# Expert blocks of four, two or one tile in a fixed series, in place of blocks of two

## The edit

A block is now four tiles, two or one. The series of block sizes is fixed at build time: 12 blocks of four, 23 of two, 17 of one, so 52 blocks and 111 tiles, and never two single blocks in a row. On the chip each expert's tiles are dealt out to blocks of four first, then of two, then of one, by a table for each kind. The raw weights are loaded in two pieces (gate and up; down), rings and semaphores go by tile, `split_plan` lays down in which tile each weight part is split, and the first two weight loads no longer wait for the first gather. The arithmetic of a tile is as before.

```diff
-ROWS_B = 2 * P
-BLOCKS = (T * TOPK + E * (ROWS_B - 1)) // ROWS_B
-TILES = 2 * BLOCKS
+SLOTS = T // P
+TILES = (T * TOPK + E * (P - 1)) // P
+QUADS = (T * TOPK // P - 3 * E) // 4
+DOUBLES = (TILES - 4 * QUADS - E) // 2
+SINGLES = TILES - 4 * QUADS - 2 * DOUBLES
...
+def spread():
+
+    left = {4: QUADS, 2: DOUBLES, 1: SINGLES}
+    order = [1]
+    for g in range(QUADS):
+        ones = (g + 1) * (SINGLES - 1) // QUADS - g * (SINGLES - 1) // QUADS
+        twos = (g + 1) * DOUBLES // QUADS - g * DOUBLES // QUADS
+        order += [4] + ([1] if ones else []) + [2] * (twos > 0) + [1] * (ones > 1) + [2] * (twos - 1)
...
-ID_RING = 8
+ID_RING, AHEAD = 12, 4
...
+def split_plan():
+
+    plan = {t: [] for t in range(TILES)}
+    for b in range(1, BLOCKS):
+        f, n, after_one = FIRST[b - 1], SIZE[b - 1], b >= 2 and SIZE[b - 2] == 1
+        early = (4 if n == 1 or not after_one else 2 if n == 2 else 1)
+        for i in range(NP):
+            if i < GU_PARTS:
+                plan[f if i < early else f + 1].append((b, i))
+            else:
+                plan[f + 2 if after_one and n == 4 else f + 1].append((b, i))
+    return plan
...
+            for kind, (size, lo, hi) in enumerate(KINDS):
+                if size > 1:
+                    then_table(nc.vector.tensor_copy(free_int[:], free_of[:]))
+                    then_table(nc.vector.tensor_scalar(whole_int[:], free_int[:], size // 2, None, ALU.arith_shift_right))
+                    then_table(nc.vector.tensor_copy(blocks[:, kind, :], whole_int[:]))
+                else:
+                    then_table(nc.vector.tensor_tensor(blocks[:, kind, :], free_of[:], forced[:], ALU.add))
+                then_table(nc.vector.tensor_tensor_scan(ends[:, kind, 1:E + 1], ones_row[:], blocks[:, kind, :], 0.0,
+                                                        ALU.mult, ALU.add))
+                if size > 1:
+                    then_table(nc.vector.tensor_scalar(ends[:, kind, 1:E + 1], ends[:, kind, 1:E + 1], float(hi - lo), None,
+                                                       ALU.min))
+                    then_table(nc.vector.tensor_tensor(taken[:, kind, :], ends[:, kind, 1:E + 1], ends[:, kind, 0:E],
+                                                       ALU.subtract))
...
-            fetch_ids(0, 0)
-            fetch_ids(1, 1)
-            fetch_ids(2, 2)
-            sp.wait_ge(h_landed[0], 32)
-            load(1, 1)
-            load(2, 2)
...
+            for b in range(AHEAD):
+                fetch_ids(b)
+            for b in range(1, 3):
+                load_down(b, load_gate_up(b))
...
+                if b and b + 2 < BLOCKS:
+                    sp.wait_ge(w_lo_done, (b - 1) * NP + GU_PARTS)
+                    e = load_gate_up(b + 2)
                     sp.wait_ge(w_lo_done, b * NP)
-                    load(b + 2, k + 2)
-            blocks(step)
...
+                    load_down(b + 2, e)
...
-            def step(b, k):
-                if b:
-                    scatter(2 * b - 2)
-                if inside(b, 2, BLOCKS):
-                    gather(b + 2, k + 2)
-                if b:
-                    scatter(2 * b - 1)
-            blocks(step)
...
+            for t in range(4):
+                gather(t)
+            for t in range(TILES):
                 if t >= 2:
...
+                    scatter(t - 2)
+                if t + 4 < TILES:
+                    gather(t + 4)
```

More of the change, by code:

```diff
@@ L863 @@
 F16 = mybir.dt.float16
-ROWS_B = 2 * P
-BLOCKS = (T * TOPK + E * (ROWS_B - 1)) // ROWS_B
-TILES = 2 * BLOCKS
+SLOTS = T // P
[3 more added lines that the diff above has]
+SINGLES = TILES - 4 * QUADS - 2 * DOUBLES
+assert SINGLES >= E + 1 and QUADS <= -(-(T * TOPK // P - 1 - 3 * E) // 4)
+KINDS = ((4, 0, QUADS), (2, QUADS, QUADS + DOUBLES), (1, QUADS + DOUBLES, QUADS + DOUBLES + SINGLES))
+BLOCKS = KINDS[-1][2]
+def spread():
[5 more added lines that the diff above has]
+        order += [4] + ([1] if ones else []) + [2] * (twos > 0) + [1] * (ones > 1) + [2] * (twos - 1)
+    assert all(order.count(n) == left[n] for n in left) and all(a + b > 2 for a, b in zip(order, order[1:]))
+    return order
+SIZE = spread()
+FIRST = [sum(SIZE[:b]) for b in range(BLOCKS + 1)]
+BLOCK_OF = [b for b in range(BLOCKS) for _ in range(SIZE[b])]
+ENTRY = [next(lo for n, lo, hi in KINDS if n == SIZE[b]) + SIZE[:b].count(SIZE[b]) for b in range(BLOCKS)]
 GU = KC * 2 * F
@@ L883 @@
 FOLD_FROM = TILES - 6
-ID_RING = 8
+ID_RING, AHEAD = 12, 4
+NP = len(W_PARTS)
+def split_plan():
[9 more added lines that the diff above has]
+    return plan
+SPLITS_AT = split_plan()
+assert [q for t in range(TILES) for q in SPLITS_AT[t]] == [(b, i) for b in range(1, BLOCKS) for i in range(NP)]
 def stage_project(nc, x_dram, w_landed, w_proj, w_gate, wexp_dram, rows, ident, ln_consts, h_dram, acc_dram, list_dram, w_raw0,
@@ L942, in stage_project @@
         ones_row = sb("c_ones_row", [P, E], F32)
-        over = sb("t_over", [P, E, 8], F32)
-        blocks = sb("t_blocks", [P, E], F32)
-        ends = sb("t_ends", [P, E + 1], F32)
+        over = sb("t_over", [P, E, SLOTS], F32)
+        tiles_of = sb("t_tiles_of", [P, E], F32)
+        blocks = sb("t_blocks", [P, 3, E], F32)
+        taken = sb("t_taken", [P, 2, E], F32)
+        forced = sb("t_forced", [P, E], F32)
+        free_of = sb("t_free_of", [P, E], F32)
+        free_int = sb("t_free_int", [P, E], I32)
+        whole_int = sb("t_whole_int", [P, E], I32)
+        ends = sb("t_ends", [P, 3, E + 1], F32)
+        skip_cols = sb("t_skip_cols", [P, 3, E], F32)
         past = sb("t_past", [P, BLOCKS, E + 1], F32)
-        first_col = sb("t_first_col", [P, E], F32)
+        first_col = sb("t_first_col", [P, 3, E], F32)
         col_part = sb("t_col_part", [P, BLOCKS, E], F32)
@@ L1023, in _ @@
                            allow_small_or_imprecise_dtypes=True).then_inc(made, 1)
-            nc.gpsimd.iota(full_rows[:], pattern=[[ROWS_B, 8]], base=0, channel_multiplier=0,
+            nc.gpsimd.iota(full_rows[:], pattern=[[P, SLOTS]], base=0, channel_multiplier=0,
                            allow_small_or_imprecise_dtypes=True).then_inc(made, 1)
[L1026 to L1029, removed]
+            for size, lo, hi in KINDS:
+                nc.gpsimd.iota(block_iota[:, lo:hi], pattern=[[1, hi - lo]], base=0, channel_multiplier=0,
+                               allow_small_or_imprecise_dtypes=True).then_inc(made, 1)
+                nc.gpsimd.iota(block_cols[:, lo:hi], pattern=[[size, hi - lo]], base=0, channel_multiplier=0,
+                               allow_small_or_imprecise_dtypes=True).then_inc(made, 1)
             nc.gpsimd.iota(expert_cols[:], pattern=[[SLOTS, E]], base=-NO_SLOT, channel_multiplier=0,
@@ L1253, in _ @@
             dve.wait_ge(counted, 1)
[L1254 to L1258, removed]
+            then_table(nc.vector.tensor_tensor(over[:], rank_ps[:, 0:E].unsqueeze(2).to_broadcast([P, E, SLOTS]),
+                                               full_rows[:].unsqueeze(1).to_broadcast([P, E, SLOTS]), ALU.is_gt))
@@ new lines, in _ @@
+            then_table(nc.vector.reduce_sum(tiles_of[:], over[:], AX_X))
+            then_table(nc.vector.tensor_scalar(tiles_of[:, 0:1], tiles_of[:, 0:1], 1.0, None, ALU.max))
+            then_table(nc.vector.tensor_tensor(free_of[:], tiles_of[:], forced[:], ALU.subtract))
+            for kind, (size, lo, hi) in enumerate(KINDS):
[12 more added lines that the diff above has]
+                                                       ALU.subtract))
+                    then_table(nc.vector.scalar_tensor_tensor(skip_cols[:, kind + 1, :], taken[:, kind, :], float(size),
+                                                              skip_cols[:, kind, :], ALU.mult, ALU.add))
+                    then_table(nc.vector.scalar_tensor_tensor(free_of[:], taken[:, kind, :], float(-size), free_of[:],
+                                                              ALU.mult, ALU.add))
@@ L1262, in _ @@
             nc.vector.scalar_tensor_tensor(ids[:, 0:NO_SLOT], found, -1.0, empty[:], ALU.add, ALU.add).then_inc(ids_made, 1)
-            then_table(nc.vector.tensor_tensor(past[:], ends[:].unsqueeze(1).to_broadcast([P, BLOCKS, E + 1]),
-                                               block_iota[:].unsqueeze(2).to_broadcast([P, BLOCKS, E + 1]), ALU.is_gt))
+            for kind, (size, lo, hi) in enumerate(KINDS):
+                then_table(nc.vector.tensor_tensor(past[:, lo:hi, :],
+                                                   ends[:, kind:kind + 1, :].to_broadcast([P, hi - lo, E + 1]),
+                                                   block_iota[:, lo:hi].unsqueeze(2).to_broadcast([P, hi - lo, E + 1]),
+                                                   ALU.is_gt))
+                then_table(nc.vector.scalar_tensor_tensor(first_col[:, kind, :], ends[:, kind, 0:E], float(-size),
+                                                          expert_cols[:], ALU.mult, ALU.add))
```

(222 more changed lines are left out.)

102 lines of the change are left out of this document (50 added, 52 removed).

## The program it belongs to

```python
x = x + layernorm(attention(layernorm(x)))
h = layernorm(x)
scores = softmax(h @ gate_w.T)              # 2048 x 16
topk_w, topk_idx = top_k(scores, 6)
cw = zeros(T, 16); cw[t, topk_idx] += topk_w
for e in range(16):
    g, u = h @ w_gate[e].T, h @ w_up[e].T   # 512 -> 352
    y = y + cw[:, e:e+1] * (silu(g) * u @ w_down[e].T)
x = x + layernorm(y)
```

## Where the time went without the edit

| | before |
|---|---|
| median of 3 runs | 1956.6 us (1954.84 to 1957.95) |
| profiled execution, its own time | 1956.04 us |
| its span in the profile | 1954.3 us |
| TensorE (PE) busy | 1777.4 us, 91% |
| VectorE (DVE) busy | 1287.7 us, 66% |
| ScalarE (ACT) busy | 1129.1 us, 58% |
| GpSimd (POOL) busy | 1010.1 us, 52% |
| mean granted TensorE clock | 0.948 |

### One profiled run, no edit

The page is one execution under the profiler, slowest core; times in us unless marked ns, Lnnn a source line. Parts: engine busy times, 40 slices in busy tenths (PEclk is TensorE's granted clock), DMA queues, the critical chain, the costliest instruction groups (busy, mean ns, idle before and its releaser), DMA issues. The chain is left out here.

```text
span 1954.3 us, 32569 instructions
## 1 busy us (share of the span) xinstructions
PE 1777.4 (91%) x10021; PEld 1491.7 (76%) x10021; DVE 1287.7 (66%) x2462; ACT 1129.1 (58%) x1687; POOL 1010.1 (52%) x785
## 2 busy tenths in 40 slices
PE   6998999999999999988753999999999999999990
PEld 6975666666766766756643999999999999999990
DVE  5424777777777777776986666666656666666654
ACT  2211677877777788761212666666666666666652
POOL 2300677888878888864431434444444444344334
PEclk9997799999999999998776999999999999999995
DMA  7564122111132111117203888888888888888878
GB/s 221 176 181 132 44 68 63 43 43 43 43 73 57 43 43 43 45 60 287 56 29 128 263 239 243 255 235 255 250 233 259 245 237 260 238 244 252 238 220 190
DMA packets 102191, 306.80 MB, mean 157 GB/s; under 512 B 21312, under 2 KB 39104, under 8 KB 90816
## 3 DMA queue, kind: packets, MB, share of 16 engines
q1 hardware_dynamic: 71664, 234.10, 36.8%
q0 software_dynamic: 30416, 71.30, 16.9%
HBM read 220.68 MB, written 67.64 MB: 148 GB/s over the span
## 5 line engine op out<-in xcount | busy, mean ns | idle before, releaser
L584 POOL TENSOR_TENSOR prob_lo<-prob,prob_hi 128x1024 fp32r<-128x1024 f32 x217 | 465.6, 2166 | 139.6 <-DVE prob_hi L664 137.5
L636 DVE TENSOR_REDUCE part_max<-a_mp 128x1 f32<-128x512 f32 (+3 forms) x640 | 380.4, 610 | 111.3 <-PE a_mp L730 53.3
L1493 POOL DMA_INDIRECT acc_rows<-m_y_out,m_row_ids x126 | 201.0, 1595 | 328.0 <-ACT m_y_out L1559 285.4
L620 ACT ACTIVATE prob<-a_sp 128x1024 f32<-128x1024 f32 x320 | 295.5, 930 | 106.2 <-PE a_sp L787 77.8
L1630 DVE TENSOR_TENSOR m_w_lo<-m_w_raw,m_w_hi 128x704 fp32r<-128x704 f32 x434 | 331.0, 799 | 2.4 <-ACT m_w_hi L1570 2.4
L1570 ACT ACTIVATE m_w_hi<-m_w_raw 128x704 fp32r<-128x704 f32 x434 | 278.5, 713 | 2.4 <-DMA m_w_raw<-wexp 2.4
L1616 DVE TENSOR_TENSOR m_at_lo<-m_at_ps,m_at_hi 128x384 fp32r<-128x384 f32 x126 | 70.3, 558 | 308.0 <-ACT m_at_hi L1551 304.5
L1485 POOL DMA_INDIRECT gathered<-h_rows,m_row_ids x126 | 159.5, 1266 | 213.4 <-DVE m_share L1610 146.2
L607 ACT ACTIVATE prob_hi<-prob 128x1024 fp32r<-128x1024 f32 x216 | 203.6, 943 | 6.9
L1559 ACT ACTIVATE m_y_out<-m_yp,m_share 128x512 f32<-128x512 f32 x126 | 87.1, 691 | 168.4 <-PE m_yp L85 168.4
L85 PE MATMUL m_up<-m_w_hi,m_ht_hi 128*128 128x352 f32 x504 | 173.3, 344 | 0.0
(11 more groups left out here) (217 smaller groups left out, 4066.6 us busy)
## 6 DMA issues: line engine op xcount, KB each, us to landing
m_w_raw<-wexp SPq DMA_DIRECT2D x63, 2176.0 KB, 10.7
qk_parts<-rows SPq DMA_DIRECT2D x64, 256.0 KB, 3.0
multi<-qk_parts SPq DMA_DIRECT2D x48, 256.0 KB, 4.6
acc_rows<-p_zeros SPq DMA_DIRECT2D x2, 4352.0 KB, 26.1
v_head<-v_all SPq DMA_DIRECT2D x16, 520.0 KB, 3.1
k_stack<-qk_parts SPq DMA_DIRECT2D x24, 256.0 KB, 4.0
q_stack<-qk_parts SPq DMA_DIRECT2D x24, 256.0 KB, 6.2
rows<-x SPq DMA_DIRECT2D x16, 256.0 KB, 3.7
```

Source lines behind the costliest of these rows:

```text
L584: nc.gpsimd.tensor_tensor(prob_lo[:, t % RING, :, c0:NB], prob[:, t % RING, :, c0:NB], f32(prob_hi[:, t % RING, :, c0:NB]), ALU.subtract). ...
L620: nc.scalar.activation(prob[:, t % RING, :, c0:NB], sp_[:, t % 2, :, c0:NB], ACT.Exp, scale=SCALE).then_inc(prob_ready, 1)
L636: nc.vector.reduce_max(part_max[:, qb, kb:kb + 1], mp[:, n % 2, 0:width], AX_X).then_inc(piece_done, 1)
L1493: nc.gpsimd.indirect_dma_start(acc_dram[sum_of(t)], bass.IndirectOffsetOnAxis(ap=row_ids[:, t // 2 % ID_RING, t % 2:t % 2 + 1], axis=0), y ...
```

## On the chip

The edit saved 3.5% of the run time.

| | before | after |
|---|---|---|
| median | 1956.96 us (1954.84 to 1957.95) | 1888.26 us (1886.19 to 1889.34) |
| ratio | | 0.9649 (95%: 0.9632 to 0.9666) |
| profiled execution, its own time | 1956.04 us | 1889.34 us |
| its span | 1954.3 us | 1887.6 us |
| TensorE busy | 1777.4 us, 91% | 1685.2 us, 89% |

The change takes 68.7 us off, 3.5%. It is faster as forecast, but 15 tiles at 6.68 us each would have been 100.2 us; 31.5 us were given back.

What follows compares the result with a forecast made beforehand. TensorE was taken to bound the expert stage: 15 tiles less give 100 us, and 13 us come back (waits 5, tables 6, start 2). 1956.6 - 100 + 13 = about 1870 us; predicted 1869 us, range 1853 to 1893.

Steps and rivals of the forecast that it cites:

- 15 tiles at 6.68 us each: Expert stage, TensorE: the change removes 15 tiles of 6.68 us from the bounding path, 100.2 us.
- The weight loads and splits that fell away with the tiles: Expert stage: the 11 weight loads and their splits removed lie beside the path and give nothing of their own.
- the waits for VectorE: Expert stage: few waits expected from weight-part splits, with 37% of VectorE's time free; 5 us given back in all.
- The tiles with five parts: Expert stage: some tiles hold five weight parts instead of four, each taking VectorE up to 0.92 us; within the 5 us.
- The strongest way to the other side: Expert stage: 10.7 us loads don't hide, or clock about 0.88; all 100 us lost, about 1965 us; slower 0.03.
- two neighbouring blocks have three tiles or more: Expert stage: at least three tiles, 20 us, with loads given out two blocks ahead; argued against 10.7 us loads not hiding.
- The tables: Routing tables: about 25 more small VectorE operations in a chain, 0.25 us each, 6 us given back.
- The start: Start of the expert stage: second expert needed after one tile instead of two, which may cost 2 us.

## Afterwards

### Why the prediction was right, and which term was off

The forecast was faster, at 1869 us with a range of 1853 to 1893; measured were 1888.3 us, a gain of 68.7 us where about 88 were expected. The range held with 5 us to spare, though 31.5 us were given back of 15 x 6.68 where the sum had 13. The main cause of the gain is that 15 tiles less run on TensorE, which was the bound: it was busy for all of 200 us in the middle of the stage, and a tile took 6.68 us. With nothing but the number of blocks of two cut from 63 to 56, 14 tiles less (and what the experts have beyond them left out), the kernel took 1864.9 us beside 1955.1, and its expert stage fell by 94.5 us, 6.75 us a tile. The weight loads and splits that fell away with the tiles gave next to nothing of their own, as forecast: in that run seven loads went too, and 14 tiles at 6.68 us are already 93.5 of the 94.5.

The term that was mis-sized is the waits for VectorE, put at 5 us from its 37% of free time. They are 23.1 us of idle TensorE in 17 waits. The 16 of them behind the later one-tile blocks cost 24.0 us of the stage, 1.50 each: that is what came back when two weight parts were split one tile earlier and these waits were gone. The step that failed: a mean share over a stage was taken for the room in each tile. The tiles with five parts, which were the ones feared, show no wait: three of the five are parts of the down matrix, and by the order of the program that product comes a tile later than the gate's. The one-tile blocks have only four parts to split, but all four between the split of the next tile's rows and the next gate matmul: VectorE gets to the first one 4.24 us into a tile of 6.68 us, needs 3.3 us for four, has the product with the gate to do between them, and is through 7.96 us after the tile's start. Three runs show that this is the cause:

- With two of the four parts moved one tile forward, 16 of 17 waits went, TensorE was busy for 200 of 200 us again, and the kernel took 1864.2 us, 90.8 us less than before in place of 68.7.
- With the gate-and-up parts split only in a block's second tile in the kernel before (the late split), which has no single blocks, there were 62 waits of 1.25 us at 62 changes of block, and it took 91.3 us longer.
- With only the product of gate and up put behind the four parts on VectorE, the waits shrank from 23.1 to 15.5 us and none went; the time was 1878.1 us. So a third of the wait is order, the rest amount.

VectorE did them in the order of the program: the second low part starts at 1105.77 us, only as the product with the gate ends (1105.34, 0.52 us), though by an estimate ScalarE had its high part done at about 1105.1 (four in 2.83 us from 1103.68). The Trainium skill, "TensorE: Matmul & The Clock Gate", section "Architectural detail: the array is 16× 32×32, not 1× 128×128", says that VectorE and ScalarE take their instructions strictly in order. The trace agrees.

The strongest way to the other side that the prediction named, loads of 10.7 us that don't hide behind a tile of 6.68, didn't happen (they come in two pieces now, which land in 4.3 to 14.3 us): neither ScalarE nor VectorE waits for a load in the expert stage, and the granted clock stays at 1.00 in the middle of it. That two neighbouring blocks have three tiles or more was argued for the loads, and there it held; the split has only the single tile itself, and there the argument wasn't applied.

The tables were put at 6 us: the chain on VectorE grew from 9.15 to 13.67 us, 4.5 us, of which 1.5 were gained back before the first gathered rows, so they cost 3.0 us; the first gate matmul came 3.5 us later. A 16-column operation in this chain takes 0.17 us and the next starts 0.21 us after it, where 0.25 was estimated. The start was put at 2 us for the second expert, needed after one tile: the first two tiles take 3.6 us more, 18.07 for 14.45, with a wait of 3.3 us after the first. With two parts split one tile earlier that wait is still there, as there is no tile before the first to put them in.

The end was not in the sum: from the last gate matmul to the end it takes 57.2 us where it took 53.2. This isn't the mixed blocks: the kernel of 56 blocks of two has 56.9 us there, while the one with the late split, which has the old 126 tiles, has 52.6. Of the 4.0 us, 3.3 lie ahead of the first operation that adds up the two sums in DRAM (19.9 us after the last gate matmul in place of 16.6), where GpSimd issues the last additions of rows to DRAM; what makes them longer where the tiles are fewer wasn't tried.

### What to carry to other kernels

Idle time of a helper engine says nothing until it is read between two deadlines: write down when its input is there and when its output is wanted in the shortest round that the change makes, and add up what it does in between, in the order of its queue. Where a variable schedule makes one round shorter, the work for the next change has to move to the round before, as soon as its buffer is free; here that was two parts of four, one tile earlier, for 22 us. And a saving in rounds of the bounding engine can be checked by itself, by running the old schedule with fewer of them.

### What the runs showed of the hardware

In these runs short holes left TensorE's clock alone, while one of 3.3 us just after the start was followed by a lower one. In the kernel before with the late split TensorE stands still for 1.25 us at every change of block, is busy for 183.56 of 200 us, and the granted clock is 1.00, the level of 2.4 GHz. At the start of the expert stage the changed kernel waits 3.3 us, until 1071.60 us; by stretches of 5 us, before:

```profile
1065.00:1070.00 5.00, 3.60 (x25) 3.30 (x24) 3.49 (x5) 4.32 (x8) 1.77 (x2) 1.00 0.96 396
1070.00:1075.00 5.00, 5.00 (x29) 4.33 (x27) 3.70 (x9) 1.98 (x4) 0.87 (x1) 1.00 0.11 43
```

and after:

```profile
1065.00:1070.00 5.00, 3.30 (x19) 2.94 (x18) 2.95 (x6) 3.78 (x6) 0.94 (x1) 0.91 1.04 433
1070.00:1075.00 5.00, 3.40 (x16) 3.36 (x17) 1.46 (x2) 0.45 (x1) 0.00 (x0) 0.77 1.04 394
1075.00:1080.00 5.00, 5.00 (x26) 4.64 (x25) 3.79 (x9) 3.34 (x7) 0.00 (x0) 0.89 0.46 192
```

The granted clock (third number from the end) is 1.00 in both stretches before; after, it is 0.77 in the stretch in which the wait ends and 0.89 in the next, so for a part of them TensorE is back at the lower level, 1.2 GHz: from 1072.84 to 1076.10 us its gate and up matmuls start every 0.29 us in place of 0.16. (The 0.91 is the rest of the low clock from before the stage, which here starts 3.5 us later.) With two parts split one tile earlier the same wait is again 3.3 us, until 1068.99, and the clock is again low behind it; with the product of gate and up put behind the four parts it is 2.6 us, and the clock stays at 1.00. The first of these, then the second:

```profile
1070.00:1075.00 5.00, 5.00 (x26) 4.92 (x25) 1.84 (x5) 2.79 (x6) 0.00 (x0) 0.66 0.93 342
```

```profile
1065.00:1070.00 5.00, 2.37 (x16) 2.20 (x15) 3.10 (x5) 1.36 (x3) 1.65 (x1) 1.00 1.02 402
1070.00:1075.00 5.00, 5.00 (x31) 4.59 (x30) 4.08 (x9) 3.74 (x8) 0.00 (x0) 1.00 0.73 290
```

The second thing: a wait of TensorE for a semaphore costs more than the idle time shown, 1.47 us for 1.25 on the mean of 62 waits and 1.50 on that of 16. Most of it is the way of counting. Idle time runs from the end that the profile gives the last matmul, 0.39 us after its start, while the matmuls before it start 0.23 us apart (1106.53 and 1106.76): that is the 0.17 us that make the single tile 1.42 us longer. The rest lies behind the wait, where the second gate matmul starts 0.24 us after the first (1108.40 and 1108.64), which is 0.16 in a tile without a wait (1402.22 and 1402.38 in the kernel before).
